# A three-layer graph network: early root products, a reordered prologue, and the split of the rounded copy between VectorE and ScalarE

## The edit

Three things. In the prologue the load of `dst` is issued only when `x` has landed; the transposes of the chunk ends go ahead of turns 3 to 6 on TensorE; `g_sum` is cleared by ScalarE in its first 6,652 columns and by GpSimd in the other 6,104, the latter only after the second `hot_a`. At a layer's end the root products of turns 0 to 4 are issued ahead of the last chunk's sum. Between layers VectorE copies all seven turned blocks and then only subtracts, while ScalarE makes the rounded half.

```diff
--- before.py
+++ after.py
@@ -109,6 +109,7 @@
         x_early = early("g", ROWS, COLS * D).rearrange("p (j d) -> p j d", d=D)
         src_i = early("g", CBLOCK, CODES).bitcast(I32)
         dst_i = early("g", P, CHUNKS * TILES).bitcast(I32).rearrange("p (c t) -> p c t", t=TILES)
+        EARLY_G = taken_cols["g"]
         ends_diag = early("g", BLOCK, 2 * RUNS).rearrange("p (n c) -> p n c", n=2 * EB)
         ends_row = early("g", P, 2 * RUNS).rearrange("p (m r) -> p m r", m=2)
         chunk_base = early("g", P, CHUNKS)
@@ -200,7 +201,7 @@
         s_apply, s_bn, s_mean, s_row = sem("s_apply"), sem("s_bn"), sem("s_mean"), sem("s_row")
         s_var, s_std, s_coef, s_norm = sem("s_var"), sem("s_std"), sem("s_coef"), sem("s_norm")
         s_back, s_backed, s_pred, s_out = sem("s_back"), sem("s_backed"), sem("s_pred"), sem("s_out")
-        s_xadd = sem("s_xadd")
+        s_xadd, s_high = sem("s_xadd"), sem("s_high")
         s_zero, s_start, s_half = sem("s_zero"), sem("s_start"), sem("s_half")
 
         w_src, w_attr, w_fact, w_gath, w_rows = (sem("w_src"), sem("w_attr"), sem("w_fact"), sem("w_gath"),
@@ -241,6 +242,12 @@
             return turn_bank(q)[0:ROWS, 0:BCOLS * len(groups(q)) * width] \
                 .rearrange("p (k g o) -> p g k o", k=BCOLS, o=width)[:, :, :, 0:D]
 
+        def split_of(h, js):
+            return h_split[:, h, :, :].rearrange("b m c -> b (m c)")[:, js.start * D:js.stop * D]
+
+        def rows_flat(js):
+            return h_rows[:, js, :].rearrange("b j d -> b (j d)")
+
         mean_all, var_all = ps_g[:, SLOTS - 1, 0:1], ps_g[:, SLOTS - 1, 1:2]
 
         def tables(layer):
@@ -248,7 +255,7 @@
             return 16 * (1 + layer * TURNS)
 
         def splits(layer):
-            return SPLITS * (1 + layer * TURNS)
+            return SPLITS + layer * TURNS
 
         def ends_bank(n):
             return ps_p[:, n // 4, n % 4 * P:(n % 4 + 1) * P]
@@ -314,9 +321,10 @@
                   .then_inc(s_codes[j], 16)
 
             sp.dma_start(x_early, rows_of(x)).then_inc(s_x, 16)
-            sp.dma_start(dst_i, dst).then_inc(s_dst, 16)
             for j in range(SLOTS):
                 load_src(one(j), j)
+            sp.wait_ge(s_x, 16)
+            sp.dma_start(dst_i, dst).then_inc(s_dst, 16)
             sp.dma_start(src_i.rearrange("b (c e) -> b c e", c=CROWS),
                          src_rows.rearrange("(b c) e -> b c e", c=CROWS)).then_inc(s_rowsrc, 16)
             sp.dma_start(cols_i, src_cols).then_inc(s_rowsrc, 16)
@@ -455,7 +463,8 @@
                         gather(zx[j][:, t, FEAT, :], src_s[j], t, s_gath[j])
                     if first and layer == 0 and j == SLOTS - 1:
                         pool.wait_ge(s_bases, 1)
-                        pool.memset(g_sum[:], 0.0).then_inc(s_clear, 1)
+                        pool.wait_ge(s_hot_a, 2)
+                        pool.memset(g_sum[:, EARLY_G:], 0.0).then_inc(s_clear, 1)
 
                 rounds(pool, step)
 
@@ -489,7 +498,7 @@
             pe.wait_ge(s_const, 6)
 
             pe.wait_ge(s_rows, 1)
-            for q in range(TURNS):
+            def turn_over(q):
                 if q >= SLOTS:
                     pe.wait_ge(s_turned, q - SLOTS + 1)
                 for k in range(BCOLS):
@@ -498,16 +507,21 @@
                                   h_rows[:, q * TCOLS + g * BCOLS + k, :], ident[0:ROWS, 0:ROWS], start=True, stop=True)
                 last.then_inc(s_turn, 1)
 
+            for q in range(SLOTS):
+                turn_over(q)
             pe.wait_ge(s_prep, 3)
             for n in range(2 * EB):
                 m, k = n // EB, n % EB
                 last = nc.tensor.transpose(ends_bank(n)[0:BLOCK, :], chunk_ends[m][:, k * BLOCK:(k + 1) * BLOCK],
                                            ident[:])
             last.then_inc(s_ends_t, 1)
+            for q in range(SLOTS, TURNS - 1):
+                turn_over(q)
             pe.wait_ge(s_prep, 6)
             for n in range(2 * EB):
                 last = mm(ends_bank(n)[:, 0:BLOCK], ones[0:BLOCK, :], ends_diag[:, n, :], start=True, stop=True)
             last.then_inc(s_ends_b, 1)
+            turn_over(TURNS - 1)
             for layer in range(LAYERS):
                 done = layer * CHUNKS
 
@@ -564,10 +578,23 @@
                     mm(ps_g[:, j, G_FEAT], g_copy[j][:, 0:FD], place_hot[j][:], start=True, stop=True) \
                         .then_inc(s_agg, 1)
 
+                def root_step(q):
+                    n = rows(q)
+                    mm(turn_bank(q)[0:n, 0:NB], w_root[0:n, layer, 0:n], turn_nodes(q), start=True, stop=False)
+
                 def step(r, j, first, last):
                     then = ahead(r, j, last, 1)
                     if then:
                         pick_a_step(*then, first and j + 1 < SLOTS)
+                    else:
+
+                        pe.wait_ge(s_weights, 6 * 16)
+                        pe.wait_ge(s_mul_a, done + CHUNKS)
+                        for q in range(TRIPLE):
+                            root_step(q)
+                        pe.wait_ge(s_mul_b, done + CHUNKS)
+                        for q in range(TRIPLE, BANKS):
+                            root_step(q)
                     sum_step(r, j, first)
                     if then:
                         pick_b_step(*then, first and j + 1 < SLOTS)
@@ -596,13 +623,12 @@
                 pe.wait_ge(s_add, done + CHUNKS)
                 further_windows(pe, mybir.EngineType.PE, no_window, run)
                 pe.wait_ge(s_whole, layer + 1)
-                pe.wait_ge(s_weights, 6 * 16)
 
                 for q in range(TURNS):
                     at = lambda g: turn_bank(q)[g * GW:(g + 1) * GW, 0:NB]
                     block_cols = lambda g: slice((q * GROUPS + g) * BCOLS, (q * GROUPS + g + 1) * BCOLS)
-                    n = rows(q)
-                    mm(turn_bank(q)[0:n, 0:NB], w_root[0:n, layer, 0:n], turn_nodes(q), start=True, stop=False)
+                    if q >= BANKS:
+                        root_step(q)
                     for g in groups(q):
                         mm(at(g), w_feat[:, layer, :], by_col(g_sum)[:, block_cols(g), :], start=False, stop=False)
                     for g in groups(q):
@@ -716,7 +742,16 @@
                     gcopy_step(r, j, first)
 
                 if layer == 0:
-                    hots(0, 0, True)
+                    far_step(0, 0, True)
+                    hot_b_step(0, 0)
+
+                    act.wait_ge(s_rows, 1)
+                    act.wait_ge(s_code, 1)
+                    act.wait_ge(s_prep, 1)
+                    nc.scalar.activation(g_sum[:, 0:EARLY_G], ones[:, 0:1].to_broadcast([P, EARLY_G]), ACT.Copy,
+                                         scale=0.0).then_inc(s_clear, 1)
+                    dist_step(0, 0, True)
+                    onehot_step(0, 0)
                 edge_step(0, 0, True)
                 rounds(act, step)
 
@@ -733,6 +768,10 @@
                     if layer < LAYERS - 1:
                         nc.scalar.activation(turn_nodes(q), at, ACT.Relu, scale=scale[0:n], bias=shift[0:n]) \
                             .then_inc(s_norm, 1)
+                        if q == TURNS - 1:
+                            for i in range(TURNS):
+                                act.wait_ge(s_backed, layer * TURNS + i + 1)
+                                copy(split_of(0, turn_cols(i)), rows_flat(turn_cols(i))).then_inc(s_high, 1)
                     else:
                         nc.scalar.activation(turn_nodes(q), at, ACT.Relu, bias=b_root[0:n, layer:layer + 1]) \
                             .then_inc(s_norm, 1)
@@ -805,16 +844,15 @@
             last.then_inc(s_code_steps, 1)
 
 
-            split_of = lambda h, js: h_split[:, h, :, :].rearrange("b m c -> b (m c)")[:, js.start * D:js.stop * D]
-            rows_flat = lambda js: h_rows[:, js, :].rearrange("b j d -> b (j d)")
-
-            def split(js, n):
-                v.tensor_copy(split_of(0, js), rows_flat(js)).then_inc(s_split, 1)
-                dve.wait_ge(s_split, n + 1)
+
+            def split_low(js):
                 v.tensor_tensor(split_of(1, js), rows_flat(js), split_of(0, js), ALU.subtract).then_inc(s_split, 1)
 
             dve.wait_ge(s_rows, 1)
-            split(slice(0, COLS), 0)
+            all_cols = slice(0, COLS)
+            v.tensor_copy(split_of(0, all_cols), rows_flat(all_cols)).then_inc(s_split, 1)
+            dve.wait_ge(s_split, 1)
+            split_low(all_cols)
 
             def hot_a_step(r, j, first, layer):
                 c = r * SLOTS + j + layer * CHUNKS
@@ -961,7 +999,7 @@
                         dve.wait_ge(s_table, tables(layer))
                         if layer == 0:
                             dve.wait_ge(s_bases, 1)
-                            dve.wait_ge(s_clear, 1)
+                            dve.wait_ge(s_clear, 2)
                             dve.wait_ge(s_zero, 2)
                         else:
```

(6 more changed lines are left out.)

## The program it belongs to

```python
def _nnconv(x, src, dst, edge_attr, ew, eb, rw, rb):
    W = (edge_attr @ ew + eb).reshape(edge_attr.shape[0], x.shape[1], rw.shape[1])
    xj = x[src]
    msg = jnp.einsum('ei,eio->eo', xj, W)
    agg = jax.ops.segment_sum(msg, dst, num_segments=x.shape[0])
    return agg + x @ rw + rb          # x @ rw is the "root" product
...
h = jnp.maximum(_layernorm(x, axis=-1), 0.0)
for i in range(N_LAYERS - 1):
    h = relu(batchnorm(_nnconv(h, src, dst, edge_attr, ...)))
h = relu(_nnconv(h, ...))
out = x + (h @ pred_w + pred_b)
```

## Where the time went without the edit

| what | us |
|---|---|
| median of three runs | 7166.87 |
| the profiled execution, its time | 7170.03 |
| its span in the trace | 7168.2 |
| TensorE, VectorE, ScalarE, GpSimd busy | 98%, 91%, 75%, 74% of the span |
| GpSimd: first gather of each layer starts at | 36.41, 2440.80 (layers 0 and 1) |
| GpSimd: first gather of the second round of layer 0 starts at | 93.95, when the first chunk's sum is done |
| ScalarE clears 10971 columns of `x_all` ahead of its first `g_copy` | 9.33, from 81.06 |
| layer 0 ends, layer 1 begins: last `x_all` add, first root product, last turn copied, first pick | 2387.61, 2389.28, 2436.41, 2437.17 |

### Profiler output for the unedited kernel

One profiled execution on the slowest core, in us unless ns is written; L12 is line 12 of the kernel. 1 busy time (PEld: TensorE's weight loads), 2 busy tenths in 40 slices (PEclk: granted clock), 3 DMA queues, 4 the chain that ended last, 5 costly groups with the idle time before them and its releaser, 6 DMA issues.

```text
span 7168.2 us, 197655 instructions
## 1 busy us (share of the span) xinstructions
PE 7059.5 (98%) x61790; PEld 6529.8 (91%) x61790; DVE 6502.6 (91%) x11117; ACT 5346.9 (75%) x16494; POOL 5319.7 (74%) x5527
## 2 busy tenths in 40 slices
PE   6999999999999899999999999989999999999999
PEld 6999999999999699999999999969999999999997
DVE  8999999999999799999999999979999999999996
ACT  5777777777777577777777777757777777777775
POOL 6777777777777677777777777767777777777775
PEclk8999999999999999999999999999999999999999
DMA  2122211211212122221112112112222211211121
GB/s 64 32 33 32 32 32 32 32 32 32 33 32 32 26 32 32 32 33 32 32 32 33 32 32 33 32 26 33 32 32 32 32 32 32 32 32 32 32 33 28
DMA packets 620034, 232.59 MB, mean 32 GB/s; under 512 B 431106, under 2 KB 619055, under 8 KB 619732
## 3 DMA queue, kind: packets, MB, share of 16 engines
q1 hardware_dynamic: 444596, 186.77, 10.2%
q0 software_dynamic: 175392, 45.25, 9.6%
HBM read 225.53 MB, written 5.94 MB: 32 GB/s over the span
## 4 chain that ended last, share of the span: by engine, by line
PE 33%; POOL 31%; issue 17%; DMA 10%; DVE 7%; DVEq 1%; POOLq 1%; SPq 0%; ACT 0%; ACTq 0%
POOL zxs L430 31%; PE ps_p L517 26%; DMA zxs<-h_table,src_s 6%; DVE zxs L911 4%; DMA src_s<-in_src 4%; PE ps_g L546 3%; PE ps_g L564 1%; DVE hots_a L825 1%; DVE picked L884 1%; PE ps_g L562 0%; PE ps_p L607 0%; PE ps_p L609 0%; DVEq L932 0%; PE ps_p L605 0%; DVE zxs L907 0%
## 5 line engine op out<-in xcount | busy, mean ns | idle before, releaser
L430 POOL DMA_INDIRECT zxs<-h_table,src_s x5481 | 5257.9, 959 | 1742.4 <-issue 1593.2
L517 PE MATMUL ps_p<-h_split,hots_a 125*128 125x320 f32 x23490 | 3647.4, 312 | 30.8 <-DVE hots_a L825 18.1
L517 PEld LDWEIGHTS ps_p<-h_split,hots_a 125*128 125x128 f32 x23490 | 3461.4, 188 | 32.4 <-DVE hots_a L825 18.9
L654 ACT ACTIVATE hots_b<-code_s,rowpart_neg 125x256 fp32r<-125x256 f16 x3915 | 1651.8, 498 | 1591.9 <-PE ps_p L517 1562.5
L517 PE MATMUL ps_p<-h_split,hots_b 125*128 125x320 f32 x15660 | 2505.4, 314 | 0.0
L517 PEld LDWEIGHTS ps_p<-h_split,hots_b 125*128 125x128 f32 x15660 | 2299.0, 188 | 175.5 <-issue 175.5
L668 ACT ACTIVATE onehot<-iota,fact_s 128x32 f32<-128x32 f32 x9396 | 2066.2, 306 | 14.8 <-DMA fact_s<-x_all 14.8
L911 DVE TENSOR_TENSOR zxs<-ps_g,zxs 128x1536 f32<-128x1536 f32 x783 | 1376.3, 1758 | 297.9 <-DMA zxs<-h_table,src_s 243.7
L884 DVE TENSOR_TENSOR picked<-ps_p,masks 128x960 f32<-128x960 f32 (+1 forms) x1566 | 1544.2, 986 | 43.6 <-PE ps_p L517 16.8
L825 DVE TENSOR_SCALAR hots_a<-code_s,rowpart 125x384 fp32r<-125x384 f16 x3915 | 1407.1, 425 | 88.6 <-PE ps_p L517 66.9
L660 ACT ACTIVATE hots_b<-hots_b 125x1280 fp32r<-125x1280 f32 x783 | 998.2, 1275 | 24.9
(11 more groups left out here) (116 smaller groups left out, 915.1 us busy)
## 6 DMA issues: line engine op xcount, KB each, us to landing
code_s<-code_table SPq DMA_DIRECT2D x783, 156.2 KB
zxs<-h_table,src_s POOLq DMA_INDIRECT x5481
attr_s<-in_edge_attr SPq DMA_DIRECT2D x783, 48.0 KB
src_s<-in_src SPq DMA_DIRECT2D x783, 6.0 KB
fact_s<-facts_table SPq DMA_DIRECT2D x780, 9.0 KB
facts_table<-x_all SPq DMA_DIRECT2D x1, 2349.0 KB, 7.5
g_sum<-in_dst SPq DMA_DIRECT2D x1, 1566.0 KB, 16.0
h_table<-zxs SPq DMA_DIRECT2D x12, 125.0 KB
```

What stands on the lines that cost most here:

```text
L430: pool.indirect_dma_start(out=to, out_offset=None, in_=h_table, in_offset=bass.IndirectOffsetOnAxis(ap=rows[:, t:t + 1], axis=0)).then_inc ...
L517: last = mm(ps_p[:, bank, 0:PART * D], hot[:, m, k * P:(k + 1) * P], h_split[:, h, m, :], start=(m == 0 and h == 0), stop=(m == PARTS - 1 ...
L654: last = nc.scalar.activation(hot_b[:, m, :], code_s[j][:, TRIPLE * P:], ACT.Abs, bias=rowpart_neg[0:ROWS, m:m + 1])
```

## Timing with the edit

Run time stayed within half a per cent, down by 0.46%.

The changed kernel takes 7133.49 us (median of five runs, 7132.58 to 7134.92) against 7167.56 us (7160.62 to 7169.26) for the kernel before on the same chip: a ratio of 0.9954, with a 95% interval of 0.9940 to 0.9969, 34 us less. The profiled execution took 7132.99 us, its span is 7131.1 us, 37.1 us under the span before.

What follows compares the result with a forecast made beforehand. GpSimd's gathers were taken to set the pace inside a layer; prologue 13 us, layer ends 18 and between layers 6 make 37 us together, so 7130 us, range 7118 to 7146.

Steps and rivals of the forecast that it cites:

- the layer ends: Three layer ends: five root products leave each tail and the last sum runs at loop speed; 5 to 7 us each, 18 in all.
- the work between layers: Two gaps between layers: last copy, table's last store and first gather move about 3 us earlier; 6 us in sum.
- That the gathers on GpSimd carry every earlier start to the end: Inside a layer: gathers of 959 ns plus about 0.3 us issue set the pace, so gain is earlier starts and shorter tails.
- The feared stretch of each gather: Loop: new phase between engines stretches each gather by 0.03 us and more, ending at 7290 us; slower was given 0.02.
- The prologue, forecast at 13 us: First layer's start: earlier norm, ends' transposes ahead of turns, and second hot_a clear of GpSimd's clear; 13 us in sum.
- The step that was mis-sized: Layer ends: five root products of about 1.03 us leave the tail, last sum takes 0.94 us instead of 1.67; 5 to 7 each.
- The step that failed: Between layers: last copy at about 2433.6, not 2436.4, so the table's last store and first gather move about 3 us earlier.
- The picks: Between layers: the picks gain only 1 us but have slack.

## Review

### Why the prediction was right, and which of its terms were not

The time was forecast at 7130 us with a range of 7118 to 7146, 37 us less than before; it came out at 7133.49 us, 34 us less (ratio 0.9954, interval 0.9940 to 0.9969), and the trace's span fell by 37.1 us. The main cause of the gain is the early root products: put alone into the kernel before, they took 22.2 us off (ratio 0.9968, interval 0.9957 to 0.9980), and the prologue's steps alone took 11.2 us off (ratio 0.9985, interval 0.9975 to 0.9994). The order of copies between layers gave nothing that could be measured: with it put back alone, the kernel still ran at 0.9954 of the time before. That the sum came out so close was luck: of its three terms, the layer ends gave 5 us more than forecast and the work between layers 6 us less.

**That the gathers on GpSimd carry every earlier start to the end: right.** The mean of a gather is 959 ns in both kernels. The prologue's 13.21 us arrived as 12.55 us at the last sum of layer 0, 256 chunks later; a loss of 0.66 us is less than traces of kernels with the same code up to there differ by (2.9 us). In the kernel before, layer 1 took 2295.79 us from its first feature product on VectorE (2451.99) to its last (4747.78), in the changed one 2295.74 (2430.57 to 4726.31). The feared stretch of each gather did not come.

**The prologue, forecast at 13 us: right.** With the load of x alone on the DMA engines, the layer norm starts 4.68 us earlier (5 was said), the transposes ahead of the turns give 3.17 (3 was said), and the second `hot_a` (the one-hot matrices that VectorE builds), no longer beside the 10.73 us clear on GpSimd, takes 1.83 us instead of 9.85. As forecast (5 to 6), only 5.36 us of those 8 arrive, for ScalarE's clear of `x_all` (9.34 us, until 82.58) holds the first `g_copy`. The block of VectorE by GpSimd shows at its ends: before, the clear ended at 84.13 and `hot_a` at 85.66; in the changed kernel the clear ends at 75.11 and a `place_hot` that began at 73.19 and else takes 0.28 us ends at 75.20. The Trainium skill, SBUF — State Buffer, section Who interferes with whom, says that a `tensor_scalar` of VectorE can need the port pair that it shares with GpSimd, and that whichever starts first holds it for its whole instruction; both cases agree.

**The layer ends, forecast at 18 us (5 to 7 each): right mechanism, too small.** They gave 7.8 us each, 23.4 in all. That five root products fit into the idle stretch held: the forecast's own figures, five times 1.03 us into 5.02, were slightly over, but back to back they took 4.36. The step that was mis-sized took every root product at its time in a busy stretch, 1.03 us, and only the sum itself at the slower speed. Three things were missed. The first root product stood behind an idle stretch and took 1.96 us from its start to the next product, not 1.03: 0.9 us more. Without a root product between them the turns follow every 3.52 us instead of 4.67, which is 1.15 and not 1.03 for each of four: 0.5 more. And the place products behind the last sum, which put it at the chunk's place, ran slow too: from that sum to the last add 1.25 us went, not 0.73, another 0.5. With the forecast's 5.9 that makes 7.8. The clock shows it. In the view by windows of TensorE alone (window, length, busy time, granted clock, DMA share, GB/s) the kernel before has

```profile
2382.50:2384.30 1.80, 1.67 (x24) 0.50 0.00 0
2384.60:2386.00 1.40, 1.35 (x8) 0.50 0.00 0
...
2389.30:2391.20 1.90, 1.90 (x2) 0.50 0.18 32
```

and the changed one

```profile
2364.80:2369.10 4.30, 4.30 (x12) 1.00 0.11 4
...
2370.00:2371.00 1.00, 0.94 (x24) 1.00 0.00 0
2371.30:2372.20 0.90, 0.82 (x8) 1.00 0.00 0
...
2375.50:2377.40 1.90, 1.90 (x12) 0.50 0.17 33
```

Before, TensorE was idle for 5 us ahead of the last sum and the granted clock was 0.50 (1.2 GHz) when it resumed; with the root products in that stretch it stays at 1.00 (2.4 GHz), the sum takes 0.94 us instead of 1.67 and its place products 0.82 instead of 1.35. The root products fill the idle time without holding up the sum, which still waits 0.86 us for VectorE. With the root products alone in the kernel before, the stretch from the last sum to the batch norm's aggregate takes 33.25 us, as in the changed kernel, against 41.03.

**Between layers, forecast at 6 us: wrong.** The step that failed was that the table's last store, issued 3 us earlier, would land as much earlier. The last copy does end earlier, 6.3 us behind the first transpose and not 8.2; it is 1.9 us and not 3, because VectorE now waits for each transposed block: TensorE turns one in about 0.85 us there, at a granted clock of 0.50, while a copy takes 0.42. The picks came 0.26 us earlier behind the first transpose, where 1 was said. But from the end of the last copy the store takes 3.27 us to land in the kernel before and 5.05 in the changed one, by their chains of waits:

```profile
2436.65 3.27 DMA h_table<-zxs
```

```profile
2414.39 5.05 DMA h_table<-zxs
```

The stores between layers carry 781 KB, and with the code load behind them they flow at about 100 GB/s for some 10 us in both kernels, from the first store on: issuing the last one sooner only lets it wait behind the others. In the kernel before, the copies and the transfer ended nearly together, so speeding up one showed nothing. With the old order of copies put back alone, the first gather came 12.60 and 12.41 us behind the first transpose, against 12.25 and 12.43. With half of the bytes per store, which leaves part of the computation out, it came 8.65 and 9.22 us behind it; with half of the bytes and the old order 10.54 in both gaps, so that the order then counts. What the slow transfer has to do with its rows shows in the DMA engines' busy share: 0.33 for the stores, which have 125 rows, 0.34 at 125 GB/s for the load of x, which has 125 rows too, and 0.88 at 335 GB/s when dst with its 128 rows is loaded. With each store issued as 112 and 13 rows, all bytes written, the share rose to 0.51, the rate to 145 GB/s, and the first gather came 9.31 and 9.32 us behind the first transpose, 3 us earlier than in the changed kernel. The time was 0.9945 of the kernel before (interval 0.9928 to 0.9961), which the times alone can't tell from the changed kernel's 0.9954. The Trainium skill, DMA: Bandwidth & Descriptors, section Why a DMA increments its semaphore by 16 and not by 1, states that a DMA uses the largest number of engines up to 16 that divides the slowest dimension of both its sides. By that, 125 rows use 5 of 16, an estimated share of 0.31, and 112 rows use all 16. The traces' 0.33 and 0.34 for 125 rows agree; for 112 rows they show shares above 5 of 16, up to 7 tenths in slices of 0.45 us, but no count of engines. Whether another split, into parts that aren't multiples of 16, would do as well was not run.

Left open: from its first gather to its last sum, layer 1 is 0.99 us shorter than before and layer 2 1.07. In layer 1 nearly all of it lies ahead of the first feature product (10.25 us from the first gather, against 11.19), in layer 2 only 0.17 us does. That first stretch varies from 9.9 to 11.2 us among the kernels with whole stores, and the loops of kernels with the same code differ by more than this 1 us, so it may be no effect of the change; it was not traced further.

### What to carry to other kernels

A store in pieces whose order of issue is improved gains nothing while the transfer of the pieces is as slow as their making: compare the last piece's time from issue to landing under both orders (here 3.27 and 5.05 us), and look at the DMA engines' busy share while it flows. Here it was near a third throughout with stores of 125 rows, and with a split into 112 rows and 13 the first reader started 3 us earlier. Work that is moved into an idle stretch of TensorE can be worth more than its own time: here root products of 1.03 us each, 5.2 us in all, were worth 7.8 us a layer, since the granted clock stayed at 1.00 for the sum and its place products that followed, and since the first of them had stood behind an idle stretch and taken 1.96 us at 0.50.

### What the runs showed that I had not expected

- The products with `g_sum` and `x_all` do not run slower at half the granted clock: the first eight behind the 3.3 us idle stretch took 1.97 us at 0.50 in the changed kernel, and eight of a later turn in the kernel before took 1.95 at 1.00. Their moving operand is read with a step of 100 columns, and their weights are 32 columns wide; which of the two makes them independent of the clock wasn't tested. The root product, which has no such step and weights of 128 columns, took 2.03 us for its two passes at 0.50 and 1.10 at 1.00.
- The load of x, alone in its queue but for small ones, ran at 125 GB/s with the DMA engines busy 0.34 of the time, so it landed at 8.95 us, not sooner; with the load of dst beside it the layer norm could only start at 13.64.
- In the tail of layer 0 the early root products bring GpSimd's clears forward onto VectorE's `hot_a`, which took 8.92 us there against 3.34 before. It seems to have cost nothing: `hot_a` was done at 2388.97, and the last turn's products only at 2402.5.
